# One read of the item list for both weight loads of an expert, and the down weights asked for right behind the up weights

**Profiler page.** The page is one execution under the profiler, slowest core; times in us unless marked ns, Lnnn a source line. Parts: engine busy times, 40 slices in busy tenths (PEclk is TensorE's granted clock), DMA queues, the critical chain, the costliest instruction groups (busy, mean ns, idle before and its releaser), DMA issues.

```text
span 1090.7 us, 19087 instructions
## 1 busy us (share of the span) xinstructions
PE 1004.9 (92%) x5440; PEld 837.4 (77%) x5441; DVE 668.3 (61%) x998; ACT 540.1 (50%) x885; POOL 269.1 (25%) x185
## 2 busy tenths in 40 slices
PE   6999899999999879999999998799999888888886
PEld 5787799988899658888888876677877766676663
DVE  5655575566765457777777855565676555555555
ACT  5444666666666455555555434413554444444431
POOL 2200212122121223333323225001243232222220
PEclk9999999999999989999999999899999999999999
DMA  9000451323214032221221062116789799988995
GB/s 308 30 0 1 132 180 54 94 96 96 76 47 100 22 123 78 77 77 60 75 77 38 20 219 58 39 39 235 198 248 297 221 276 287 289 239 253 287 283 187
DMA packets 75278, 150.46 MB, mean 138 GB/s; under 512 B 11120, under 2 KB 38128, under 8 KB 74992
## 3 DMA queue, kind: packets, MB, share of 16 engines
q1 hardware_dynamic: 67392, 131.48, 36.7%
q0 software_dynamic: 7856, 18.62, 8.1%
HBM read 146.14 MB, written 14.02 MB: 147 GB/s over the span
## 4 chain that ended last, share of the span: by engine, by line
PE 55%; SPq 17%; issue 15%; DVE 5%; DMA 3%; ACT 3%; POOL 2%; DVEq 0%; POOLq 0%; ACTq 0%
PE ps L316 14%; PE ps L317 13%; PE ps L318 13%; SPq L852 10%; PE ps L677 6%; SPq L1022 2%; PE ps L881 2%; DMA w_raw<-in_w 1%; SPq L1026 1%; POOL wo_l L456 1%; SPq L1025 1%; PE ps L736 1%; PE ps L743 1%; PE ps L753 1%; PE ps L349 1%
## 5 line engine op out<-in xcount | busy, mean ns | idle before, releaser
L895 DVE TENSOR_TENSOR w_l<-w_raw,w_h 128x1408 fp32r<-128x1408 f32 x76 | 123.8, 1641 | 79.2 <-ACT w_h L891 72.6
L891 ACT ACTIVATE w_h<-w_raw 128x1408 fp32r (+1 forms) x76 | 103.4, 1374 | 99.8 <-DMA w_raw<-in_w 93.8
L316 PE MATMUL ps<-w_h,xeT_h 128*128 x288 | 101.9, 354 | 36.6 <-DVE w_l L895 36.1
L881 PE MATMUL ps<-w_and_lists,hT 128*128 (+3 forms) x264 | 121.6, 596 | 1.3 <-DMA w_and_lists<-in_w 1.3
L699 POOL TENSOR_TENSOR lw_l<-lw_raw,lw_h 128x1024 fp32r<-128x1024 f32 x32 | 77.1, 2414 | 146.6 <-ACT lw_h L695 146.1
L997 POOL DMA_INDIRECT xe<-xn_scratch,take x37 | 37.4, 1011 | 269.2 <-DVE ob L964 189.8
L317 PE MATMUL ps<-w_l,xeT_h 128*128 x288 | 97.4, 338 | 0.0
L318 PE MATMUL ps<-w_h,xeT_l 128*128 x288 | 97.2, 337 | 0.0
L316 PEld LDWEIGHTS ps<-w_h,xeT_h 128*128 128x128 f32 x288 | 58.0, 201 | 42.7 <-issue 42.5
L881 PEld LDWEIGHTS ps<-w_and_lists,hT 128*128 128x128 f32 (+1 forms) x264 | 47.9, 189 | 45.8 <-issue 45.0
L316 PE MATMUL ps<-xT_hi,lw_h 128*128 128x512 f32 x192 | 77.5, 403 | 0.0
(11 more groups left out here) (305 smaller groups left out, 2587.1 us busy)
## 6 DMA issues: line engine op xcount, KB each, us to landing
w_raw<-in_w SPq DMA_DIRECT2D x78, 704.0 KB
w_and_lists<-in_w SPq DMA_DIRECT2D x38, 512.0 KB
w_and_lists<-in_w SPq DMA_DIRECT2D x38, 192.0 KB
rkB<-rk_scratch SPq DMA_DIRECT2D x56, 128.0 KB, 3.2
wq_raw<-in_Wq SPq DMA_DIRECT2D x8, 512.0 KB, 4.7
wo_raw<-in_Wo SPq DMA_DIRECT2D x16, 256.0 KB, 2.8
lw_raw<-in_kwT SPq DMA_DIRECT2D x8, 512.0 KB, 3.4
lw_raw<-in_qwT SPq DMA_DIRECT2D x8, 512.0 KB, 3.4
```

The source lines that it names most:

```text
L316: nc.tensor.matmul(out_ap, lh, rh, start=first, stop=False)
L881: m = e.matmul(ps[:, 6 + k, :], hT[r, k, c, :], w2_raw[r, slot(w), c, :], start=c == 0, stop=c == FC - 1)
L891: e.activation(w13_h[:, k, n, :, :], w13_raw[:, slot(raw), n, :, :], ACT.Copy).then_inc(w13_hi_s, 1)
L895: e.tensor_tensor(w13_l[:, k, n, :, :], w13_raw[:, slot(raw), n, :, :], w13_h[:, k, n, :, :], ALU.subtract).then_inc(w13_ready, 1)
```

**Starting point.**

| what | value |
|---|---|
| median of three runs | 1093.2 us |
| profiled execution, its own time | 1092.43 us |
| its span | 1090.7 us |
| PE busy over the span | 1004.9 us (92%) |
| DVE, ACT, POOL busy | 668.3, 540.1, 269.1 us |
| granted TensorE clock, mean | 0.978 |
| share of line 852 (a list value read into a register) of the chain that ended last, on SyncE | 10% |
| ScalarE's wait for w1 and w3 (line 891) in the stretch from 840 to 1066 us | 86.7 us, 44 times |

**Computes.**

```python
top_w, top_i = top_k(softmax(xf @ gate_w.T), 6)
xb = rows of xf sorted by expert                       # 3072 rows in all
h  = silu(xb @ w1[e]) * (xb @ w3[e])                   # 512 -> 352, twice
y  = scatter_add(top_w * (h @ w2[e]))                  # 352 -> 512, back to the tokens
out = x + y + silu(xf @ sw1) * (xf @ sw3) @ sw2
```

**Modification.** One function reads an item's four list values, and both loads of the item take them from it. In the run-time loop the down weights of item m + 5 are now asked for directly behind its up weights; they were those of item m + 4. The first items are written out so that the order of requests in them stays as it was, up to one more request for w2 (item 6) ahead of the loop. The waits for free buffers are the same ones, and slots behind the last item are gathered and added as before.

```diff
+        def ex_values(e, m):
+            static = isinstance(m, int) and m < 4
             ex, new = item_value(e, EXPERT, m, E - 1), item_value(e, LOADED, m)
-            static = isinstance(m, int) and m < 4
             raw, held = (m, 0) if static else (raw_slot(e, m), item_value(e, HELD, m, 3))
+            return ex, new, raw, held
...
-        def ex_load_w2(e, m, k, before):
+        def ex_load_w2(e, m, k, before, values):
-            ex, new = item_value(e, EXPERT, m, E - 1), item_value(e, LOADED, m)
-            w = m if isinstance(m, int) and m < 4 else raw_slot(e, m)
+            ex, new, raw, held = values
...
-                e.wait_ge(d_ps, m + item_value(e, HELD, m, 3) + (NSH - 3))
+                e.wait_ge(d_ps, m + held + (NSH - 3))
...
-            for m in range(2):
-                ex_load_w13(e, m + 5, 1 - m, m + 3)
-                ex_load_w2(e, m + 4, m, 3)
+            values += [ex_values(e, m) for m in range(5, 7)]
+            for m in (5, 6):
+                ex_load_w13(e, m, m % 2, m // 2 + 1, values[m])
+                ex_load_w2(e, m - 1, (m - 1) % 2, (m - 1) // 2 + 1, values[m - 1])
+            ex_load_w2(e, 6, 0, 4, values[6])
             with e.Fori(1, last_i - 1) as i:
                 for k in range(2):
-                    ex_load_w13(e, i * 2 + (k + 5), 1 - k, i + (k + 3))
-                    ex_load_w2(e, i * 2 + (k + 4), k, i + 3)
+                    values = ex_values(e, i * 2 + (k + 5))
+                    ex_load_w13(e, i * 2 + (k + 5), 1 - k, i + (k + 3), values)
+                    ex_load_w2(e, i * 2 + (k + 5), 1 - k, i + (k + 3), values)
```

More of the change, by code:

```diff
@@ L1031, in perceiver_block, with ex_load_w13 @@
         w2_t = w2[:, (FC - 1) * P:FF, :]
-        def ex_load_w13(e, m, k, before):
+        def ex_values(e, m):
+            static = isinstance(m, int) and m < 4
             ex, new = item_value(e, EXPERT, m, E - 1), item_value(e, LOADED, m)
-            static = isinstance(m, int) and m < 4
             raw, held = (m, 0) if static else (raw_slot(e, m), item_value(e, HELD, m, 3))
+            return ex, new, raw, held
+        def ex_load_w13(e, m, k, before, values):
+            ex, new, raw, held = values
             for n, w in enumerate((w1_r, w3_r)):
-                if not static:
+                if not isinstance(m, int) or m >= 4:
                     e.wait_ge(w13_ready, m * 2 + (held * 2 + (n - 3)))
@@ L1057, in ex_load_w2 @@
             else:
-                e.wait_ge(d_ps, m + item_value(e, HELD, m, 3) + (NSH - 3))
+                e.wait_ge(d_ps, m + held + (NSH - 3))
                 e.sem_inc(acc_turn, 1)
             e.wait_ge(w2_in[k], before * 32)
-            load_w2(e, k, w, w2_r[bass.ds(ex, 1)].rearrange("e p c d -> p (e c) d"),
+            load_w2(e, k, raw, w2_r[bass.ds(ex, 1)].rearrange("e p c d -> p (e c) d"),
                     w2_t[bass.ds(ex, 1)].rearrange("e p d -> p (e d)"), cond=new)
@@ L1187, in _ @@
             last_i = last_turn(e)
-            ex_load_w13(e, 0, 0, 1)
-            ex_load_w13(e, 1, 1, 1)
-            ex_load_w2(e, 0, 0, 1)
+            values = [ex_values(e, m) for m in range(2)]
+            ex_load_w13(e, 0, 0, 1, values[0])
+            ex_load_w13(e, 1, 1, 1, values[1])
+            ex_load_w2(e, 0, 0, 1, values[0])
+            values += [ex_values(e, m) for m in range(2, 5)]
             for m in (2, 3, 4):
-                ex_load_w13(e, m, m % 2, m // 2 + 1)
+                ex_load_w13(e, m, m % 2, m // 2 + 1, values[m])
             for m in (1, 2, 3):
-                ex_load_w2(e, m, m % 2, m // 2 + 1)
-            for m in range(2):
-                ex_load_w13(e, m + 5, 1 - m, m + 3)
-                ex_load_w2(e, m + 4, m, 3)
+                ex_load_w2(e, m, m % 2, m // 2 + 1, values[m])
+            values += [ex_values(e, m) for m in range(5, 7)]
+            for m in (5, 6):
+                ex_load_w13(e, m, m % 2, m // 2 + 1, values[m])
+                ex_load_w2(e, m - 1, (m - 1) % 2, (m - 1) // 2 + 1, values[m - 1])
+            ex_load_w2(e, 6, 0, 4, values[6])
             with e.Fori(1, last_i - 1) as i:
                 for k in range(2):
-                    ex_load_w13(e, i * 2 + (k + 5), 1 - k, i + (k + 3))
-                    ex_load_w2(e, i * 2 + (k + 4), k, i + 3)
+                    values = ex_values(e, i * 2 + (k + 5))
+                    ex_load_w13(e, i * 2 + (k + 5), 1 - k, i + (k + 3), values)
+                    ex_load_w2(e, i * 2 + (k + 5), 1 - k, i + (k + 3), values)
             for k in range(2):
-                for s, n, uses in ((w13_in[k][0], 16, 3 - k), (w13_in[k][1], 16, 3 - k), (w2_in[k], 32, 2)):
+                for s, n, uses in ((w13_in[k][0], 16, 3 - k), (w13_in[k][1], 16, 3 - k), (w2_in[k], 32, 3 - k)):
                     e.wait_ge(s, last_i * n + uses * n)
```

**Outcome.** Run time went down by 4.4%.

The kernel takes 1044.9 us after the change (median of 8 runs, 1042.25 to 1050.54) against 1093.3 us before in the same measurement. The ratio is 0.956, with a 95% interval of 0.954 to 0.958: 48.4 us less, where 18 us had been forecast.

What follows compares the result with a forecast made beforehand. The prediction took SyncE's instructions, then nearly full DMA engines, to bound the kernel: of SyncE's 60 us only 16 to 20 us could come, taken as 18 us. It forecast 1075 us, range 1064 to 1087 us.

Steps and rivals of the forecast that it cites:

- SyncE's instructions set the pace: From about 800 to 1058 us the chain runs through SyncE's own instructions, 9.7 us an item, without a long buffer wait.
- the second reading of the four values: In SyncE's requests for each item, the change removes this repeated read, 2.5 us of the item's 9.7 us.
- SyncE's whole saving, 60 us: Between 840 and 1066 us, some 24 items would give back 60 us were SyncE the only limit.
- the DMA engines are next: From 840 to 1066 us, about 200 us of unchanged DMA work would need 206 to 210 us at 0.95 to 0.97.
- 16 to 20: The us given back between 840 and 1066 us once DMA work fills a share of 0.95 to 0.97.
- The stretch before 840 us: The part of the kernel before 840 us was called full already and was to give nothing.
- The earlier down request adds a wait: Asking for w2 of item m + 5 earlier waits for an older down product before the next up request; little effect expected.
- an up request stands three items ahead of its use: With four raw buffers, the next up request was said to stand some three items ahead of its use despite the wait.
- the prediction's own first step: Where SyncE asks for experts' weights, 9.7 us an item, weights are used as they land; TensorE is busy 24.92 of 30 us.

**Why the prediction was wrong in size.**

The main cause of the gain is that SyncE reads four list values for each item in place of eight. With the reads alone halved, in the old order of requests, the kernel took 1035.6 us; with the new order alone, and eight reads, 1093.9 us, no different from before (ratio 0.9998, 0.9981 to 1.0015). The change takes 1044.9 us, and 1075 us had been predicted, with a range of 1064 to 1087 us.

**SyncE's instructions set the pace, and the second reading of the four values is 2.5 us of an item's 9.7 us: right.** Before, 27 items followed each other at 9.42 us on average, and the profile shows no wait of SyncE from 800 to 1020 us. After, SyncE needs 6.2 to 7.1 us for an item where it waits for nothing, and the mean with its waits is 7.62 us. The difference of 1.80 us for 27 items is 48.5 us; 48.4 us were measured.

**SyncE's whole saving, 60 us, cannot come, because the DMA engines are next: this is the step that failed.** The prediction took the DMA share for the filling of an engine: 88.4% of 226 us is 200 us of work that stays the same, and at a full 0.95 to 0.97 it still needs 206 to 210 us. But the share is the time that packets are under way, and not a fraction of a highest rate. In the window from 900 to 930 us it went from 0.94 to 1.04 while the rate went from 295 to 354 GB/s: 11% more share, 20% more bytes. With the reads alone halved it reached 366 GB/s at 1.05. With half of each up matrix left out of the kernel after the change it was 0.97 at only 273 GB/s. So equal shares stood for quite different rates. Nor did the work stay the same: taken as time at a share of 1, it was 3.30 us for each MB before (60.57 MB from 840 to 1066 us) and 3.04 us after (57.04 MB from 840 to 1012 us).

By bytes the sum would have been another one. The trace of before held a hint, in its 40 slices of 5.65 us from 840 to 1066 us:

```profile
GB/s 296 300 114 197 275 254 223 320 256 289 303 271 310 234 314 324 229 287 290 309 260 284 311 166 173 234 190 345 218 286 316 256 315 252 291 319 235 317 227 333
DMA packets 17510, 60.57 MB, mean 268 GB/s; under 512 B 2188, under 2 KB 2188, under 8 KB 17509
```

Two slices ran at 333 and 345 GB/s. At these rates 60.57 MB are 176 to 182 us, an estimate that leaves 44 to 50 us to gain, not 16 to 20; at the 354 GB/s of the window after the change it is 55 us. Moving a third fewer weight bytes in the old kernel brought only 5.7 us (1087.5 us), which shows that its DMA engines were not what held it. The stretch before 840 us, which the prediction called full, gained too: the up weights that had been asked for at 841.63 us went out at 835.04 us.

The Trainium skill, in "Perfetto Trace Analysis", section "Identifying the Most-Contended Engine", says to judge the DMA by its throughput in place of its occupancy, "since 16 DMA engines make occupancy misleading". This trace agrees: 0.94 at 295 GB/s and 1.04 at 354 GB/s. The same page, section "Engine Utilization", counts 358 GB/s as 100% for a core and about 120% as the practical most of one core that runs alone; by that the window of before stood at 82% (an estimate from the page's figure), and the highest window here, 366 GB/s, at 102%.

**What comes next is TensorE, with the DMA engines close behind.** With the reads alone halved its items follow each other every 7.24 us, it is busy 30.00 of 30 us from 900 to 930 us, and ScalarE never waits for up weights from 800 to 1020 us. From 9.42 to 7.24 us is 2.18 us, or 59 us for 27 items, against 57.6 us measured. The prediction's own sum for SyncE alone, 60 us, comes near this by luck: SyncE alone would go down to about 6.7 us an item, and it is TensorE that stops the gain. TensorE's pace could be read before the change. The first items, whose weights had been fetched ahead, were split 7.2 us apart (ScalarE before the change, start us, us):

```profile
774.98 2.63 ACT L891 ACTIVATE w_h<-w_raw 128x1408 fp32r x2
782.21 2.63 ACT L891 ACTIVATE w_h<-w_raw 128x1408 fp32r x2
...
796.69 2.63 ACT L891 ACTIVATE w_h<-w_raw 128x1408 fp32r x2
```

**The earlier down request adds a wait, and little is lost, because an up request stands three items ahead of its use: right in sign, wrong in size and in the reason.** With four reads, the new order costs 9.3 us (1044.9 against 1035.6 us). The down request waits for a down product, and the next up request stands behind it. In the chain after the change, the down product ends at 868.05 us, the down request goes out at 868.36 us, and the next up request only at 873.97 us. SyncE spends 19.9 us in such waits from 800 to 1020 us, where it spends 12.6 us in the old order with four reads.

The three items of lead were not there even before, as the prediction's own first step implies: weights that are used as soon as they land have none to spare. Here are an up request (SPq) and the split of the same weights (ACT), first before the change, then twice after it:

```profile
906.54 1.09 SPq L1022 DMA_DIRECT2D w_raw<-in_w  x2
910.99 1.38 ACT L891 ACTIVATE w_h<-w_raw 128x1408 fp32r x1 [1.25 <-DMA w_raw<-in_w]
```

```profile
874.68 0.64 SPq L1022 DMA_DIRECT2D w_raw<-in_w  x2
879.05 1.38 ACT L891 ACTIVATE w_h<-w_raw 128x1408 fp32r x1 [0.54 <-DMA w_raw<-in_w]
...
927.86 1.11 SPq L1022 DMA_DIRECT2D w_raw<-in_w  x2
939.90 1.38 ACT L891 ACTIVATE w_h<-w_raw 128x1408 fp32r x1 [1.09 <-DMA w_raw<-in_w]
```

Before, the request stood 4.5 us ahead, half an item. After, the wait at 868 us leaves 4.4 us. From there SyncE asks for an item every 6.7 us, but the items are split only every 7.6 us (eight items from 879.05 to 939.90 us), and ScalarE waits for weights in every one of them. So the requests queue up, until one is 12.0 us old before its weights are split. In this stretch the DMA engines do set the pace, as the prediction had it, but at 354 GB/s and not at 295. In the old order with four reads the up requests of the same items stood 12.4 to 14.9 us ahead, and ScalarE did not wait.

ScalarE waited 36.4 us in all for up weights from 800 to 1020 us after the change, at most 1.9 us at a time. With half of each up matrix left out, it waited 3.3 us and the loss was gone (1036.1 us), though the up requests stood only 4.1 to 5.6 us ahead.

The rise of the granted clock, from 0.94 (between its levels of 1.2 and 2.4 GHz) to 1.00 (2.4 GHz) in the window from 900 to 930 us, goes along with TensorE's fuller work: it was busy 24.92 of 30 us before and 29.86 us after. It has no term of its own in the gain, since SyncE's chain accounts for it; no run kept the clock apart.

**What to carry to other kernels.**

Where the chain runs through an engine's own small instructions, price their removal up to the pace of the next engine, and read that pace from a stretch in which the engine still had its data ahead of time (here 7.2 us for TensorE), not from its mean. Price the DMA by bytes over the highest rate that a window or slice shows for transfers of the same kind, and not by what a share leaves to 1. When two loads share their values, keep the order in which their buffers come free: a request that must wait for its buffer, put ahead of one that needn't, eats the lead of the second. How long a transfer then takes decides whether that lead was needed.

**What the runs showed of the hardware.**

Reading a list value into a register of SyncE is not free: eight reads were about 5 of 9.7 us an item, some 0.63 us each with the load itself (0.27 us) and the register instructions around it. Here it is in the trace of the run with the new order and eight reads (chain that ended last, start us, us, what), where two pieces are one value and the two values stand 0.56 us apart:

```profile
902.06 0.27 SPq L852
902.36 0.15 SPq L852
902.62 0.27 SPq L852
902.92 0.15 SPq L852
```

A DMA share of about 1 stood for different rates: 354 GB/s at 1.04 with whole up weights, 273 GB/s at 0.97 when each of their rows was half as long.
